# Attention-weighted sums as 64 by 64 tiles in a decoder kernel on eight cores

## Chip, cores and metric

The kernel runs on the 8 cores of one Trainium2 chip, with no exchange between them: each core computes one of the eight batch entries. The metric is the device time in microseconds of the slowest core, as the median of several runs.

## What is computed

One decoder layer with three blocks, each followed by a layer norm. Only the first matters here. In the reference it is (cut):

```python
def _L0_attn_ref(x, weight_qkv, weight_out):          # x: (8, 100, 1024), axes l, n, e
    qkv = jnp.einsum('lne,fe->lnf', x, weight_qkv)
    q, k, v = jnp.split(qkv, 3, axis=-1)              # 16 heads of 64, q scaled by 1/8
    attn = jnp.einsum('lnhd,mnhd->nhlm', q, k)        # over l, m = 0..7, for each of 100 n
    attn = jnp.where(causal, attn, -jnp.inf)
    attn = jax.nn.softmax(attn, axis=-1)
    out = jnp.einsum('nhlm,mnhd->lnhd', attn, v).reshape(l, n, e)
    return jnp.einsum('lne,fe->lnf', out, weight_out)
x = _layernorm(x + _L0_attn_ref(x, L0_attn_weight_qkv, L0_attn_weight_out), axis=-1)
```

The attention runs over the eight batch entries, separately for each of the 100 positions n. Cross attention to a context of 722 rows and a gated feed-forward block (4096 wide) follow; both work on the result of this one.

## The kernel before

Each engine has its own instruction order, written out by hand, and semaphores tie them together. One stream of weight blocks of up to 128 by 2048 numbers comes in through SP's queue, in a fixed order, into a ring of buffers `raw`; a block is asked for when the block that held its buffer has been used up. Matmul inputs that need it are split into a high and a low part (`hi` by ACT, L490; `lo` by DVE, L754). Others are multiplied as plain f32.

Keys and values are never formed. The query is carried through the key weights (`qt`, L1275), the scores come from the raw inputs `x` (L1290), and the softmax weights are applied to the raw inputs as well: the result `y` is multiplied with the value weights afterwards (L1377) and with the output weights (`dense("self_o", ...)`, its first rows L1192, L1196, L1199).

The positions come in 13 groups (NG) of GQ = 8. A group has GR = 64 rows in `x_grp` (8 positions by 8 batch entries). Two groups lie one above the other in the 128 partitions, so there are NT = 7 tiles t, the last with one group only. `prob_t[rows, t, :]` holds the softmax weights of a group: 64 rows by 128 (8 positions by 16 heads).

The weighted sums stand at L1349 to L1366. For each tile t, each half u of the features and each chunk i of 128 features, one matmul per group e takes `x_grp` (64 rows by 128 features) as weights and streams the 128 columns of `prob_t`. Group 0 uses rows 0 to 63 of the array and group 1 rows 64 to 127, and they write different banks (`y_bank`). The result is 128 features by 128 columns. That is 8 x 13 = 104 matmuls. Each half u signals `y_done`; ACT (L548) copies the banks of u = 0 and DVE (L880) those of u = 1 into `y`. From tile 2 on, PE waits for the copies of two tiles before. Tile 1 waits for the copies of the softmax weights and of the last keys.

Around it: before it PE multiplies context rows with the folded key weights (`keys("ctx_a", ...)`, L1170 to L1172). After it come the value weights (L1377): the first 64 records use up the first block. On SP, `x_own` is loaded after `y_done` reaches 14, and behind that the blocks of `self_o` from the third on, each when its buffer is free (`v_done`).

The lines quoted below are those of the stage.

Of the kernel before, what the change touches and what calls it, by code (L numbers as in the profile page):

```python
# [26 lines left out]
P = 128  # L27
# [5 lines left out]
DH = D // H  # L33
GQ = 8
NG = -(-N // GQ)
GR = GQ * NB
# [252 lines left out]
def place(nc):  # L289

    wanted, placed = [], {}

    def note(name, shape, dt, first=P_Q, last=P_MLP, at=None):
        if at is None:
            size = -(-int(np.prod(shape[1:])) * 4 // 64) * 64
            wanted.append((-size, name, first, last))

    Buffers(note)
    for less, name, first, last in sorted(wanted, key=lambda w: w[0]):
        size = -less  # L300
        at = -(-nc.sbuf_base // 64) * 64
        for a, b in sorted((a, b) for a, b, f, l in placed.values() if not (l < first or f > last)):
            if at + size > a and at < b:
                at = b
        placed[name] = (at, at + size, first, last)
        assert at + size <= nc.sbuf_usable_end, (name, at + size)

    def alloc(name, shape, dt, first=P_Q, last=P_MLP, at=None):
        return nc.alloc_sbuf_tensor_at(name, shape, dt, offset=placed[at or name][0])

    return Buffers(alloc)
# [33 lines left out]
def build(nc, blocks, xT, x_own, x_all, x_grp, w_kr, mod_a, mod_b, seg_rows, seg_keys, const, key_table, out):  # L345
    with ExitStack() as ctx:
        m = place(nc)
        bank = [ctx.enter_context(nc.psum_tensor(f"bank{i}", [P, MB], F32)) for i in range(8)]
# [21 lines left out]
        def qt_bank(j, e):  # L370

            return 4 + 2 * (j % 2) + e

        def y_bank(g, u):

            return 4 * (1 - g // 2 % 2) + 2 * u + g % 2
# [791 lines left out]
        def _(pe):  # L1168
            def three(dst, xh, xl, wh, wl, first, last):
                pe.matmul(dst, xh, wh, start=first, stop=False)  # L1170
                pe.matmul(dst, xl, wh, start=False, stop=False)  # L1171
                return pe.matmul(dst, xh, wl, start=False, stop=last)  # L1172
# [87 lines left out]
            for j in range(2 * HP):  # L1260
# [10 lines left out]
                for c in range(4):  # L1271
                    at = hp % 2 * D + (4 * half + c) * P
                    for e in range(2):
                        rows = slice(DH * e, DH * (e + 1))
                        ins = pe.matmul(bank[qt_bank(j, e)][:, c * N:(c + 1) * N], w[rows, at:at + P], m.qT[rows, hp, :], start=True, stop=True)  # L1275
# [22 lines left out]
            for kc in range(KC):  # L1298
                for c in range(LC):
                    for e in range(2):  # L1300
                        at = c * D + kc * P + DH * e
                        ins = pe.matmul(bank[2][DH * e:DH * (e + 1), kc * RR:(kc + 1) * RR], w[:, at:at + DH], m.w_kr[:, c, :],
                                        start=(c == 0), stop=(c == LC - 1))
# [35 lines left out]
            for t in range(NT):  # L1339
                n = min(2, NG - 2 * t)  # L1340
                pe.wait_ge(sem["s_prob"], 1 if t < 4 else 2)
                ins = pe.transpose(bank[t // 4][0:n * GR, t % 4 * P:(t % 4 + 1) * P],
                                   m.prob[:, 2 * t:2 * t + n, :].rearrange("p g k -> p (g k)"), ident)
# [6 lines left out]
            for t in range(NT):  # L1350
                n = min(2, NG - 2 * t)
                if t == 1:

                    pe.wait_ge(sem["p_dve"], 2)
                    pe.wait_ge(sem["key_act"], 4)
                    pe.wait_ge(sem["key_dve"], 4)
                for u in range(2):
                    if t >= 2:
                        pe.wait_ge(sem["y_dve" if u else "y_act"], 2 * t - 2)
                    for i in range(4):  # L1360
                        kc = 4 * u + i
                        for e in range(n):
                            rows = slice(GR * e, GR * (e + 1))
                            ins = pe.matmul(bank[y_bank(2 * t + e, u)][:, i * P:(i + 1) * P], m.x_grp[rows, t, kc * P:(kc + 1) * P],  # L1364
                                            m.prob_t[rows, t, :], start=True, stop=True)
                    ins.then_inc(sem["y_done"], 1)  # L1366

            pe.wait_ge(sem["y_act"], NG)
            for hp in range(HP):
                if hp % 2 == 0:  # L1370
                    w = whole(FIRST["self_v"] + hp // 2)
                for kc in range(KC):
                    if hp == 0 and kc == 4:
                        pe.wait_ge(sem["y_dve"], NG)
                    for e in range(2):
                        at = kc * 2 * P + hp % 2 * P + e * DH
                        ins = pe.matmul(bank[hp // 4][DH * e:DH * (e + 1), hp % 4 * N:(hp % 4 + 1) * N], w[:, at:at + DH],  # L1377
                                        m.y[:, kc, 2 * hp + e, :], start=(kc == 0), stop=(kc == KC - 1))
# [25 lines left out]
            for name, n, b0, done in (("uq", 4, 2, "uq_done"), ("qr", 2, 6, "qr_done")):  # L1404
                for j in range(n):
# [10 lines left out]
                    for c in range(QCC):  # L1416
                        t = slice(c * MB, (c + 1) * MB)
                        ins = three(bank[b0 + j][0:N, :], m.qch[:, c, :], m.qcl[:, c, :], hi[:, t], lo[:, t], c == 0, c == QCC - 1)
# [6 lines left out]
            for f in range(HP):  # L1425
# [7 lines left out]
                for i in range(2):  # L1433
                    for c in range(LC):
                        at = (2 * (f % 4) + i) * KVC + c * P
                        for e in range(2):
                            ins = pe.matmul(bank[f % 4][DH * e:DH * (e + 1), (LC * i + c) * N:(LC * i + c + 1) * N],  # L1437
                                            w[:, at + DH * e:at + DH * (e + 1)], m.qn_t[:, 2 * f + i, :], start=True, stop=True)
# [10 lines left out]
            for j in range(4):  # L1449
                w = whole(FIRST["fo"] + j)  # L1450
                for u in range(2):
                    for i in range(2):
                        kc = 2 * j + i
                        r = 32 * (kc % 4)
                        ins = pe.matmul(bank[6 + u][r:r + 32, :], m.a_rep[:, kc, 0:2 * RA], w[:, i * D + u * MB:i * D + (u + 1) * MB],
                                        start=(kc < 4), stop=(kc >= 4), skip_group_check=True)
# [3 lines left out]
            for f in range(NT):  # L1460
                n = min(2, NG - 2 * f)
# [6 lines left out]
                for i in range(n):  # L1468
# [4 lines left out]
                    ins = pe.transpose(b[0:RR, at:at + GK], m.win[:, 2 * f + i, KVC:ROW], con[0:GK, C_IDENT:C_IDENT + GK])  # L1473
# [19 lines left out]
            for hp in range(HP):  # L1493
                part = pe.matmul(bank[5][:, hp * RA:(hp + 1) * RA], m.wap[:, hp * P:(hp + 1) * P], con[:, C_SEL:C_SEL + RA],
                                 start=True, stop=True)
# [55 lines left out]
            for u in range(4):  # L1551
# [4 lines left out]
                for i in range(4):  # L1556
                    h = 4 * u + i
                    for c in range(LC):
                        at = (h % 8 * LC + c) * P
                        for e in range(2):  # L1560
                            ins = pe.matmul(bank[uv_bank[u]][DH * e:DH * (e + 1), i * N:(i + 1) * N], w[:, at + DH * e:at + DH * (e + 1)],
                                            m.lat[:, c, h, :], start=(c == 0), stop=(c == LC - 1))
# [6 lines left out]
            for f in range(4):  # L1569
# [4 lines left out]
                for i in range(2):  # L1574
                    for q in range(2):
                        at = (2 * i + q) * P
                        ec = 2 * f + i
                        ins = pe.transpose(bank[g_bank[f]][:, at:at + P], m.gt[:, q, ec * P:(ec + 1) * P], ident)
# [7 lines left out]
            for kc in range(KC):  # L1586
                ins = three(bank[3][0:N, 0:H * RA], m.xah[:, kc, :], m.xal[:, kc, :], m.gh[:, kc, :], m.gl[:, kc, :], kc == 0, kc == KC - 1)
# [21 lines left out]
            for c in range(4):  # L1609
# [3 lines left out]
                rows = slice(DH * (c % 2), DH * (c % 2 + 1))  # L1613
                for i in range(4):
                    hp = 4 * (c // 2) + i
                    ins = pe.matmul(bank[f_bank[c]][0:N, i * N:(i + 1) * N], m.q2_t[rows, hp, :], m.k2_t[rows, hp, :], start=True, stop=True)
# [44 lines left out]
            for c in (3, 2, 0, 1):  # L1661
                pe.wait_ge(sem["f_prob"], 4)
                for i in range(4):
                    ins = pe.transpose(bank[f_bank[c]][0:N, i * N:(i + 1) * N], m.fprob[:, c, i * N:(i + 1) * N], ident_n)
# [7 lines left out]
            for c in range(4):  # L1672
                for i in range(4):
                    h = 2 * (4 * (c // 2) + i) + c % 2
                    ins = pe.matmul(bank[4][0:MK, 0:N], m.z_tok[:, h, :], m.fprob_t[:, c, i * N:(i + 1) * N],
                                    start=(c == 0 and i == 0), stop=(c == 3 and i == 3))
# [132 lines left out]
```

## Time and profile before

| | |
|---|---|
| median of 3 runs | 421.84 us (421.0 to 423.05) |
| profiled execution, its time | 422.16 us |
| its span, slowest core (core 3) | 420.3 us |
| spans of the cores | 406.6 to 420.3 us |
| PE busy | 390.5 us (93%), 2983 matmul records and 2983 weight loads |
| DVE, ACT, POOL busy | 302.2, 238.8, 23.5 us |
| DMA | 120.67 MB, mean 287 GB/s |
| chain that ended last, by engine | PE 62%, DVE 17%, DMA 13%, ACT 5%, issue 3% |

The profile follows one execution on the slowest of its cores. PE is the engine of matmuls; PEld are its weight loads, which overlap them. Matmuls are pipelined, and the ends of their records are modelled, so the distance between starts tells more than the length of one. "issue" means that an engine stood and waited for nothing that the profile shows. Where a row names a core, it is of that core; otherwise it is of core 3.

### The profile page before, as it was taken

The page shows a single profiled execution, that of the slowest core. Times are in us where ns is not written, and L with a number is a line of the kernel's source. Part 1 is how long each engine was busy: PE and PEld are TensorE (multiplying, and loading weights), DVE is VectorE, ACT ScalarE, POOL GpSimd, SP SyncE. Part 2 cuts the span into 40 slices and gives each one's busy share as a digit, 9 for nine tenths or more (in the row PEclk, how much of TensorE's full clock was granted, in tenths as well). Part 3 has the DMA queues.
Part 4 walks back from the last instruction along what each step waited for, and adds up shares of the span by engine and source line. Part 5 has one row for each costly group of instructions (what it writes and reads, how often), then busy time and mean ns, then how long its engine had stood idle before and what let it go on. Part 6 is the DMA issues. An engine that isn't in the chain of part 4 may idle for free.

```text
span 420.3 us, 6970 instructions; the slowest of 8 cores (406.6 to 420.3 us)
## 1 busy us (share of the span) xinstructions
PE 390.5 (93%) x2983; PEld 298.7 (71%) x2983; DVE 302.2 (72%) x364; ACT 238.8 (57%) x271; POOL 23.5 (6%) x22
## 2 busy tenths in 40 slices
PE   6899698999999959999997899999999999999993
PEld 3568697999696747869775677767576766767672
DVE  1567349278695924455966899899698978989785
ACT  2557351164555323427636666896696685966760
POOL 0000000005001850000000000000000000000000
PEclk9699899999999988859999999999999999999998
DMA  7999999957999977994799999899789999999701
GB/s 137 311 333 327 319 348 322 337 228 222 264 338 346 306 224 241 315 345 145 210 301 317 338 350 341 291 342 314 260 313 313 335 340 347 345 340 350 289 0 39
DMA packets 18314, 120.67 MB, mean 287 GB/s; under 512 B 2415, under 2 KB 3008, under 8 KB 6076
## 3 DMA queue, kind: packets, MB, share of 16 engines
q1 hardware_dynamic: 17370, 117.92, 85.2%
q0 software_dynamic: 624, 1.33, 1.3%
q10 hardware_dynamic: 290, 0.98, 0.6%
q8 instruction: 23, 0.38, 0.4%
q14 instruction: 7, 0.06, 0.1%
HBM read 118.83 MB, written 1.39 MB: 286 GB/s over the span
## 4 chain that ended last, share of the span: by engine, by line
PE 62%; DVE 17%; DMA 13%; ACT 5%; issue 3%; SPq 0%; DVEq 0%; ACTq 0%
DMA raw<-blocks 13%; PE bank L1170 12%; PE bank L1172 12%; PE bank L1171 12%; DVE lo L754 11%; PE bank L1364 3%; ACT hi L490 3%; PE bank L1245 3%; PE bank L1484 3%; PE bank L1199 2%; PE bank L1437 2%; PE bank L1192 2%; PE bank L1531 1%; PE bank L1275 1%; PE bank L1506 1%
## 5 line engine op out<-in xcount | busy, mean ns | idle before, releaser
L754 DVE TENSOR_TENSOR lo<-raw,hi 128x2048 fp32r<-128x2048 f32 (+2 forms) x87 | 184.5, 2154 | 31.7 <-ACT hi L490 31.1
L490 ACT ACTIVATE hi<-raw 128x2048 fp32r<-128x2048 f32 (+2 forms) x87 | 153.2, 1794 | 41.3 <-DMA raw<-blocks 17.5
L1170 PE MATMUL bank<-hi,hh 128*100 128x512 f32 x128 | 51.1, 399 | 0.0
L1172 PE MATMUL bank<-lo,hh 128*100 128x512 f32 x128 | 50.3, 393 | 0.0
L1171 PE MATMUL bank<-hi,hl 128*100 128x512 f32 x128 | 50.2, 392 | 0.0
L1170 PEld LDWEIGHTS bank<-hi,hh 128*100 128x100 f32 x128 | 21.0, 164 | 9.1 <-DVE lo L754 0.9
L1172 PEld LDWEIGHTS bank<-lo,hh 128*100 128x100 f32 x128 | 21.0, 164 | 8.5
L1171 PEld LDWEIGHTS bank<-hi,hl 128*100 128x100 f32 x128 | 21.1, 165 | 7.7
L1170 PE MATMUL bank<-hi,acth 128*100 128x512 f32 (+1 forms) x68 | 26.0, 382 | 0.0
L1172 PE MATMUL bank<-lo,acth 128*100 128x512 f32 (+1 forms) x68 | 25.9, 380 | 0.0
L1171 PE MATMUL bank<-hi,actl 128*100 128x512 f32 (+1 forms) x68 | 25.8, 379 | 0.0
L1275 PE MATMUL bank<-qT,raw 64*128 64x100 f32 x256 | 16.3, 277 | 1.2 <-ACT qt L513 0.5
L1290 PE MATMUL bank<-qt,x_all 128*64 128x128 f32 x208 | 14.3, 295 | 3.3 <-DMA w_kr<-w_kr 3.3
L833 DVE COPY qt<-bank 128x400 f32<-128x400 f32 x16 | 13.6, 852 | 4.6 <-PE bank L1275 4.2
L1275 PEld LDWEIGHTS bank<-qT,raw 64*128 64x128 f32 x256 | 15.2, 187 | 2.3 <-ACT qt L513 1.1
L1290 PEld LDWEIGHTS bank<-qt,x_all 128*64 128x64 f32 x208 | 13.9, 151 | 3.5 <-DMA w_kr<-w_kr 3.5
L453 POOL DMA_INDIRECT win<-key_table,keyi x13 | 15.2, 1168 | 19.9 <-DMA key_table<-row 16.6
L513 ACT ACTIVATE qt<-bank 128x400 f32<-128x400 f32 x16 | 13.8, 860 | 4.0 <-PE bank L1275 3.6
L720 ACT ACTIVATE gate_s<-bank 100x512 f32<-100x512 f32 x8 | 4.7, 598 | 20.0 <-PE bank L1630 20.0
L1170 PE MATMUL bank<-kvh,hi 128*128 128x320 f32 x48 | 15.0, 313 | 0.0
L1172 PE MATMUL bank<-kvl,hi 128*128 128x320 f32 x48 | 14.8, 309 | 0.0
L1171 PE MATMUL bank<-kvh,lo 128*128 128x320 f32 x48 | 14.8, 309 | 0.0
(295 smaller groups left out, 668.2 us busy)
## 6 DMA issues: line engine op xcount, KB each, us to landing
raw<-blocks SPq DMA_DIRECT2D x93, 1024.0 KB, 10.2
raw<-blocks SPq DMA_DIRECT2D x8, 768.0 KB, 13.3
raw<-blocks SPq DMA_DIRECT2D x8, 512.0 KB, 12.1
x_grp<-x_grp SPq DMA_DIRECT2D x1, 3584.0 KB, 33.6
x_all<-x_all SPq DMA_DIRECT2D x1, 3200.0 KB, 22.6
b_raw<-mod_b SPq DMA_DIRECT2D x3, 256.0 KB, 6.5
key_table<-row ACTq DMA_DIRECT2D x1, 640.0 KB, 8.7
con<-const SPq DMA_DIRECT2D x1, 593.0 KB, 15.0
```

The lines of the kernel that those rows point to most:

```text
L453: pool.indirect_dma_start(out=m.win[:, g, :], out_offset=None, in_=key_table, in_offset=bass.IndirectOffsetOnAxis(ap=m.keyi[:, g:g + 1], a ...
L490: act.activation(m.hi[H_PLACE[i]][:, 0:w], m.raw[p][:, 0:w], ACT.Copy).then_inc(sem["w_hi"], 1)
L513: act.activation(m.qt[:, kc:kc + 4, :, 2 * hp], bank[qt_bank(j, 0)][:, 0:4 * N].rearrange("p (c n) -> p c n", n=N), ACT.Copy)\
L754: dve.tensor_tensor(m.lo[s][:, 0:w], m.raw[s][:, 0:w], m.hi[t][:, 0:w].bitcast(F32), ALU.subtract)\
L833: dve.tensor_copy(m.qt[:, kc:kc + 4, :, 2 * hp + 1], bank[qt_bank(j, 1)][:, 0:4 * N].rearrange("p (c n) -> p c n", n=N))\
L1170: pe.matmul(dst, xh, wh, start=first, stop=False)
L1171: pe.matmul(dst, xl, wh, start=False, stop=False)
L1172: return pe.matmul(dst, xh, wl, start=False, stop=last)
L1245: ins = pe.transpose(bank[b][0:width, i * N:(i + 1) * N], tok[:, at:at + width], ident_n)
L1275: ins = pe.matmul(bank[qt_bank(j, e)][:, c * N:(c + 1) * N], w[rows, at:at + P], m.qT[rows, hp, :], start=True, stop=True)
L1290: ins = pe.matmul(bank[t // 4][GR * e:GR * (e + 1), t % 4 * P:(t % 4 + 1) * P], m.x_all[:, kc, group(g) * NB:(group(g) + GQ) * NB], in_hea ...
L1364: ins = pe.matmul(bank[y_bank(2 * t + e, u)][:, i * P:(i + 1) * P], m.x_grp[rows, t, kc * P:(kc + 1) * P], m.prob_t[rows, t, :], start=Tru ...
```

## The change

Each matmul of the stage is cut in two by columns of the array. c = 0 takes the first 64 features of the chunk as weights and writes partitions 0 to 63 of the bank, c = 1 the other 64 and writes partitions 64 to 127. The moving columns are the same 128 of `prob_t` for both. So a chunk of a full tile is four matmuls on four tiles of 64 by 64, and in the last t it is two. Waits, signals, banks and copies stay.

```diff
@@ -1359,10 +1359,12 @@
                         pe.wait_ge(sem["y_dve" if u else "y_act"], 2 * t - 2)
                     for i in range(4):
                         kc = 4 * u + i
-                        for e in range(n):
-                            rows = slice(GR * e, GR * (e + 1))
-                            ins = pe.matmul(bank[y_bank(2 * t + e, u)][:, i * P:(i + 1) * P], m.x_grp[rows, t, kc * P:(kc + 1) * P],
-                                            m.prob_t[rows, t, :], start=True, stop=True)
+                        for c in range(2):
+                            for e in range(n):
+                                rows, cols = slice(GR * e, GR * (e + 1)), slice(DH * c, DH * (c + 1))
+                                ins = pe.matmul(bank[y_bank(2 * t + e, u)][cols, i * P:(i + 1) * P],
+                                                m.x_grp[rows, t, kc * P + DH * c:kc * P + DH * (c + 1)],
+                                                m.prob_t[rows, t, :], start=True, stop=True)
                     ins.then_inc(sem["y_done"], 1)
```

On PE, the first three tiles before; a row is a line of the kernel, the output's and the inputs' names, the output's shape, and how many in a row:

```order
L1364 MATMUL bank<-prob_t,x_grp 128x128 [waits p_act,x_grp_loaded]
L1364 MATMUL bank<-prob_t,x_grp 128x128 x15
L1364 MATMUL bank<-prob_t,x_grp 128x128 [waits key_dve,key_act,p_dve]
L1364 MATMUL bank<-prob_t,x_grp 128x128 x15
L1364 MATMUL bank<-prob_t,x_grp 128x128 [waits y_act]
L1364 MATMUL bank<-prob_t,x_grp 128x128 x7
```

and the same piece with the change:

```order
L1365 MATMUL bank<-prob_t,x_grp 64x128 [waits p_act,x_grp_loaded]
L1365 MATMUL bank<-prob_t,x_grp 64x128 x31
L1365 MATMUL bank<-prob_t,x_grp 64x128 [waits key_dve,key_act,p_dve]
L1365 MATMUL bank<-prob_t,x_grp 64x128 x31
L1365 MATMUL bank<-prob_t,x_grp 64x128 [waits y_act]
L1365 MATMUL bank<-prob_t,x_grp 64x128 x15
```

Nothing has moved; between the same waits there are twice as many matmuls with half as many output rows. The program's length grows by 208 matmuls, each of them two passes with a weight load each.

On PE, the end of the stage and the first product with the value weights, with the change (before, the first three rows had x3, none and x3 with 128x128, and the others were the same at L1377):

```order
L1365 MATMUL bank<-prob_t,x_grp 64x128 x7
L1365 MATMUL bank<-prob_t,x_grp 64x128 [waits y_dve]
L1365 MATMUL bank<-prob_t,x_grp 64x128 x7
L1379 MATMUL bank<-y,raw_54 64x100 [waits raw_loaded_4,y_act]
L1379 MATMUL bank<-y,raw_54 64x100 x7
L1379 MATMUL bank<-y,raw_54 64x100 [waits y_dve]
```

The last tile has 16 matmuls in place of 8, and what stands behind it is unchanged.

## Rows read from the trace of the kernel before

**Rows 1.** Spans of the cores, two of the eight.

```profile
core 0: 419.4 us, clock 0.964
...
core 3: 420.3 us, clock 0.956
```

**Rows 2.** Chain that ended last, 82 to 109 us: start us, us, what.

```profile
82.25 12.70 PE bank L1364 x208
94.95 2.92 PE bank L1377 x64
...
97.89 5.66 DMA raw<-blocks
...
103.58 1.92 ACT hi L490
...
105.53 2.46 DVE lo L754
```

**Rows 3.** The stage's line L1364: duration ns min/median/max, starts; who waited for it.

```profile
L1364 PE MATMUL bank<-prob_t,x_grp x208: 272/272/373, 82.2 to 94.7; 64*128 64x128 f32 x104
...
  DVE y L880: 3.9, 7
  ACT y L548: 3.7, 6
```

**Rows 4.** Timeline, ACT and DVE in the stage: start us, us, what [idle before <-releaser].

```profile
86.97 1.08 ACT L548 ACTIVATE y<-bank 128x512 f32<-128x512 f32 x2 [0.70 <-PE bank L1364]
87.86 1.29 DVE L880 COPY y<-bank 128x512 f32<-128x512 f32 x2 [0.50 <-PE bank L1364]
88.75 1.09 ACT L548 ACTIVATE y<-bank 128x512 f32<-128x512 f32 x2 [0.70 <-PE bank L1364]
```

**Rows 5.** Timeline of PE, other plain f32 stretches.

```profile
57.14 2.03 PE L1302 MATMUL bank<-w_kr,raw 128*64 128x64 f32 x64
59.01 5.41 PE L1290 MATMUL bank<-qt,x_all 128*64 128x128 f32 x80
...
188.79 2.05 PE L1531 MATMUL bank<-wprob_t,win 80*128 80x128 f32 x16
```

**Rows 6.** Lines L1302 and L1377, and L1455 in the timeline of PE.

```profile
L1302 PE MATMUL bank<-w_kr,raw x64: 219/222/222, 57.1 to 59.0; 128*64 128x64 f32 x64
L1377 PE MATMUL bank<-y,raw x256: 249/249/300, 94.9 to 105.8; 128*64 128x100 f32 x128
164.23 3.67 PE L1455 MATMUL bank<-raw,a_rep 128*32 128x512 f32 x32
```

**Rows 7.** The page: busy engines, and the DMA queue of instructions (packets, MB, share).

```profile
PE 390.5 (93%) x2983; PEld 298.7 (71%) x2983; DVE 302.2 (72%) x364; ACT 238.8 (57%) x271; POOL 23.5 (6%) x22
...
q8 instruction: 23, 0.38, 0.4%
```

**Rows 8.** Timeline of PE on core 4, behind the end of L1302.

```profile
61.05 1.03 PE L1290 MATMUL bank<-qt,x_all 128*64 128x128 f32 x8 [1.05 <-issue]
```

**Rows 9.** Core 4: busy us by window, clock, DMA share; queue q8 in 58.5 to 58.8.

```profile
53.80:59.80 6.00, 6.00 (x136) 6.00 (x133) 5.29 (x3) 4.51 (x4) 0.00 (x0) 1.00 1.12 373
...
q8 instruction: 1, 0.02, 20.0%
```

**Rows 10.** Core 3: windows; PE, PEld, DVE, ACT, POOL, then clock, DMA share, GB/s.

```profile
82.60:89.80 7.20, 7.20 (x134) 7.20 (x132) 4.66 (x11) 4.38 (x9) 0.00 (x0) 1.00 1.00 376
89.80:97.30 7.50, 7.50 (x134) 7.38 (x132) 5.82 (x18) 5.41 (x8) 0.00 (x0) 1.00 0.18 61
```

**Rows 11.** Core 3: queue q8 in 83.6 to 83.9, 90.0 to 90.2, 98.6 to 98.8.

```profile
q8 instruction: 1, 0.02, 28.4%
...
q8 instruction: 1, 0.02, 28.7%
...
q8 instruction: 1, 0.02, 37.4%
```

**Rows 12.** Waits of PE on core 3: total us, times, longest us.

```profile
PE bank L1437 <- issue: 4.9, 6, 1.9
```

## Prediction

> **What bounds the kernel now.** I read the cores first. The slowest core is number 3; its span of 420.3 us goes with a time of 422.16 us, so 1.9 us lie around the span, and core 0 of the same die is next with 419.4 us [rows 1]. The sum below is made against this execution; the median of the runs, 421.84 us, lies 0.32 us lower.
>
> Then the chain that ended last, around the changed line [rows 2]. All 208 records of L1364 are on it for 12.70 us, then the first part of L1377 for 2.92 us. After that comes a weight block (5.66 us by DMA), its split on ACT and DVE, and the product with the output weights. The block could not be asked for before L1377 had freed a buffer. So what the stage gains or loses moves everything behind it by the same amount: PE, the free buffer, the transfer. The stage has no slack.
>
> Who waits in the stage? Not PE: it is busy throughout [rows 3]. ACT and DVE empty a tile's banks in 1.08 and 1.29 us, and start on the next tile 1.8 us after the last (86.97 and 88.75 us for ACT), when PE has it ready; they wait 3.7 and 3.9 us for PE in all [rows 3, 4]. A somewhat faster PE would not be held up by them.
>
> **How long a matmul takes.** Each f32 matmul of the code is two records (two passes): 104 became 208. Untiled, with 128 moving columns, they start 112 ns apart: 16 records in 2.05 us, of which the last lasts 0.28 us [rows 5]. In L1364 the two row halves work at once: 208 records in 12.7 us are 61 ns each. Counted in steps, the six full tiles make 96 steps with both halves at work, and the last tile, which holds one group, 16 with one: 112 steps by 112 ns are 12.5 us. With halves by columns it is the same: 80 records of L1290, 64 in pairs and 16 alone, take 5.41 us, so (5.41 - 0.27) / 48 = 107 ns to a step [rows 5]. A tile of 64 columns is thus not through with its 128 moving columns sooner than one of 128.
>
> **The change part by part.** It removes 104 matmuls (208 records and as many weight loads) and adds 208 (416 and 416). Waits, banks, copies and DMAs stay; the count behind each wait doubles.
>
> Streaming: if four tiles work at once, 384 records make 96 steps, and the last tile, now two column halves, makes 32 / 2 = 16 steps. That is 112 steps again. At 109 ns, between the 107 of L1290 and the 112 of L1364, they take 12.2 to 12.3 us. **Gain: 0.3 us.** Between 0 (steps stay at 112 ns) and 0.6 us (107 ns).
>
> That four can be at work is not shown for 64 by 64, but for 128 by 32. A record of L1455 has 512 moving columns, at the pace above some 430 ns, yet 32 of them are through in 3.67 us, 115 ns each: four at once [rows 6]. The program gives it several matmuls for two strips before the next two strips come up, so the engine must let later tiles pass earlier ones. I take it for granted here and price the opposite as a rival.
>
> Issue: the engine must take up 832 instructions in 12.25 us, 14.7 ns each. The densest stretch shown is L1302: 64 records and 64 loads in 2.03 us, 15.9 ns each with the last one's 0.22 us, 14.4 ns without [rows 5, 6]. It is short; the longest dense one, L1377, ran 512 instructions at 21.4 ns each, and there the moving columns set the pace [rows 6]. So 14.7 ns is at the edge of what is shown. Bounds: no cost, or 21.4 ns for each of 832, which is 17.8 us (+5.1 us). I take no cost, since L1302 is the nearest by form.
>
> **Instruction supply** is the term that decides. The instructions themselves come by DMA: 23 packets of queue q8 for 2 x 2983 records, about 256 to a packet [rows 7]. On core 4, the dense L1302 is followed by a hole: PE stops in the middle of L1290 for 1.05 us, with "issue" as the cause [rows 8]. The packet had started at about 58.7 us, took 20.0% of 16 engines' 0.3 us, 0.96 us, and PE resumed at 61.05 us, some 1.5 us after landing [rows 9]. Counting 256 instructions back from the hole, PE entered that block at about 53.8 us (136 + 133 records to 59.8 us) [rows 9]. So the packet for the next block is asked for when a block is entered, and with the DMA engines full (share 1.12 there) it took 7.2 us until it could be used. A block that is used up sooner than its successor arrives stops PE.
>
> On core 3, counted on in blocks of 256 from the same place of the program (134 + 132 records in each of the next two [rows 10]), PE enters new blocks at about 82.6, 89.8 and 97.3 us, and packets start at about 83.7, 90.1 and 98.7 us [rows 11]. A window's count takes in what straddles its edges and leaves out the waits that are instructions of their own. With the change a block lasts 256 x 14.7 ns = 3.8 us, and the boundaries come at 82.6, 86.4, 90.2 and 94.0 us. Step by step:
> - The block needed at 86.4 is the packet of 83.7: 28.4% of 4.8 us is 1.4 us, plus 1.5 us, ready at 86.6. **0.2 us late.**
> - The next is asked for at 86.4 to 86.6, needed at 90.4. The DMA engines are full until 90 us (share 1.00 up to 89.8) and mostly idle behind that (0.18 in the next 7.5 us) [rows 10]. A latency as on core 4 gives 93.8; a start as soon as the engines fall idle, at 90.2, plus 1.0 and 1.5 us, gives 92.7. I take the latter, the nearer row in place and time. **2.3 us late** (bounds 0 and 3.4).
> - The third is asked for at 92.7 with idle engines, where packets started 0.3 to 1.4 us behind the boundary [rows 10, 11]; with 1.3 + 1.0 + 1.5 it is ready at 96.5, needed at 96.5. **Nothing** (bound: 7.2 - 3.8 = 3.4 us late, with core 4's latency once more).
>
> Sum: 422.16 - 0.3 + 0.2 + 2.3 = **424.4 us** against this execution, and 424.1 us against the median. Since the third boundary can only cost, I put 424.2 us. L1377 behind it gets its blocks later too, but it uses one up in 5.5 us, and only its first 64 records are on the chain.
>
> The Trainium skill (Runtime: NRT & Kernel Launch, Instruction fetch mechanics) says that refills of 256 instructions are fetched while the last are executed, and that crossing from one to the next is mostly hidden. By that rule the sum would stop at 421.9 us, which is rival A; the hole on core 4 speaks against it for a dense stretch.
>
> **Rivals.** *A, supply keeps up.* If packets in the stage come as early as the one at 90.1 us (0.3 us behind its boundary), no boundary stops PE: 422.16 - 0.3, or 421.5 us against the median. For it: no hole in the present stage, and core 3 shows none after L1302, where its 80 records of L1290 follow without a break [rows 5]. Against: the DMA engines are full in the first 8 us. Chance 0.28.
>
> *B, only two tiles at once.* Tiles of one row half might share the path of the moving data. Then 416 records go in pairs: 208 steps by 109 ns are 22.7 us, +10 us: 432 us. L1455 with four strips on the same rows speaks against. 0.08.
>
> *C, issue is the limit.* At 21.4 ns per instruction +5.1 us: 427 us. It decides from 17.8 ns upward (12.7 us + 2.1 us over 832). 0.10.
>
> *D, faster.* Core 3 also stands for 4.9 us in L1437 with "issue" as the cause, 1.9 us at most at once [rows 12]. If that depends on where in a block the instructions lie, 832 - 416 more of them ahead may move it away: 422.16 + 2.2 - 4.9 = 419.5 us, or 417 us with A. It would have to go on core 0 too, which ends at 419.4 us [rows 1]. Or a 64 by 64 tile is through with its columns in half a step, and the stage takes 6.4 us: 415.8 us. Against it stand the steps of L1290, which are no shorter with 64 columns [rows 5]. Chance of D in both ways 0.08. The Trainium skill (TensorEngine Tiling (Array Packing), Theoretical Speedup) gives up to 2x for each dimension of 64 or less; that speaks of matmuls that are small by themselves, and here large ones are cut.
>
> *Forecast*, supply costs 1 to 4 us: 0.46.
>
> **How the numbers follow.** A measurement of this kernel can tell about 0.5% (2.1 us) from no change. The forecast's own range is 422.8 to 426 us; I put 0.08 of its 0.46 below 423.9 us, which is within 0.5%. Same is A with this, 0.28 + 0.08 = 0.36; slower is the rest of the forecast with B and C, 0.38 + 0.08 + 0.10 = 0.56; faster is D, 0.08. The range of 8 in 10 leaves out D and B and the far end of C: 421.0 to 428.0 us.
>
> **What would show it.** In the changed profile: L1365 with 416 records and idle time before it put down to "issue", one hole of 2 to 3 us in its middle and next to none elsewhere, q8 packets some 4 to 6 us apart; between the holes four records to 109 ns. The stage then takes 14 to 16 us. A stage of 12.3 us without holes would mean A; about 23 us with two records at a time, B; a steady 17 to 21 ns per instruction without holes, C. L1437 without its stall on cores 0 to 3 would mean D. The prediction is wrong if the stage takes more time and the end does not move with it.

## The result, and the profile after

The changed kernel takes 428.11 us (median of 4 runs, 426.59 to 438.89), the kernel before on the same chip 421.99 us (421.0 to 423.05). The ratio is 1.0108, with a 95% interval of 1.0062 to 1.0153: the change costs 4.6 us, between 2.6 and 6.5. Two of the four values, 428.82 and 438.89 us, are of disturbed (slow) runs: the median holds them, while the ratio, and what is called undisturbed below, leaves such runs out. The profiled execution took 426.59 us; the slowest core is now number 7.

The spans, which answer to [rows 1]:

```profile
core 0: 411.7 us, clock 0.975
...
core 3: 415.1 us, clock 0.965
...
core 7: 424.8 us, clock 0.950
```

The chain that ended last, on core 7 from 80 us (start us, us, what), against [rows 2]:

```profile
80.27 3.87 PE bank L1365 x136
84.14 0.83 issue
84.97 3.72 PE bank L1365 x128
88.69 2.20 issue
90.89 3.94 PE bank L1365 x128
94.89 1.55 PE bank L1365 x24
```

The stage is still on the chain from end to end, but now in three pieces with two standstills between them. The groups of core 7 (line, engine, operation, tile, shape, count, then busy us, mean ns of one, then idle us before them and its cause), against [rows 3]:

```profile
L1365 PE MATMUL bank<-prob_t,x_grp 64*64 64x128 f32 x416 | 13.1, 271 | 3.1 <-issue 3.0
L1365 PEld LDWEIGHTS bank<-prob_t,x_grp 64*64 64x64 f32 x416 | 12.2, 133 | 4.0 <-issue 4.0
```

And PE's timeline of the stage on cores 3 and 7:

```profile
80.29 7.66 PE L1365 MATMUL bank<-prob_t,x_grp 64*64 64x128 f32 x264
90.15 5.26 PE L1365 MATMUL bank<-prob_t,x_grp 64*64 64x128 f32 x152 [2.20 <-issue]
95.33 3.91 PE L1379 MATMUL bank<-y,raw 128*64 128x100 f32 x86
```

```profile
80.20 3.94 PE L1365 MATMUL bank<-prob_t,x_grp 64*64 64x128 f32 x136
84.97 3.72 PE L1365 MATMUL bank<-prob_t,x_grp 64*64 64x128 f32 x128 [0.83 <-issue]
90.89 5.53 PE L1365 MATMUL bank<-prob_t,x_grp 64*64 64x128 f32 x152 [2.20 <-issue]
```

Both holes lie where a block of 256 instructions ends: behind 136 records, and behind 128 more (264). Each record has one weight load, and counted over the program the holes stand behind PE's weight loads number 844 and 972; the stage begins behind number 708. The second hole is on all eight cores (1.6 to 2.8 us), the first is 0.3 to 0.8 us on five of them, 0.2 us on cores 2 and 3, and absent on core 5. Between the holes 128 records and 128 loads take 3.72 us, 14.5 ns to an instruction. On core 7 the packet of instructions (queue q8) that belongs to the second hole started at 88.6 us, though its block had been entered at 85.0:

```profile
q8 instruction: 1, 0.02, 19.0%
```

(queue q8 in 88.5 to 88.8 us: 19.0% of 0.3 us on 16 engines is 0.9 us, so it had landed at 89.5, and PE went on at 90.9, 1.4 us later.) The page counts 25 packets in place of 23 [rows 7].

The stage, from the first record of L1365 to the first of L1379, took 12.7 us on every core before. Now it takes 14.2 to 17.5 us, on the mean of the cores 16.1 us, so it costs 3.4 us. Two things in these profiles needed experiments: whether the holes are supply, and what the standstills of L1437 [rows 12] do. They are gone from cores 0 to 3 and stand on cores 4 to 7 instead (L1439 now, core 7):

```profile
PE bank L1439 <- issue: 6.0, 6, 1.9
```

### The profile page after: what moved, and what is told of

Its sections match the earlier page's. It is cut to its first block, busy times and chain, and to the rows that moved or that the text cites. A ratio compares the mean times of both kernels' runs of the same rounds, so it can differ in the third digit from the quotient of the medians.

```text
span 424.8 us, 7386 instructions; the slowest of 8 cores (411.7 to 424.8 us)
## 1 busy us (share of the span) xinstructions
PE 391.8 (92%) x3191; PEld 299.3 (70%) x3191; DVE 302.9 (71%) x364; ACT 238.9 (56%) x271; POOL 22.5 (5%) x22
## 4 chain that ended last, share of the span: by engine, by line
PE 60%; DVE 19%; DMA 12%; ACT 4%; issue 4%; SPq 0%; DVEq 0%; ACTq 0%
DVE lo L754 12%; DMA raw<-blocks 12%; PE bank L1170 12%; PE bank L1172 12%; PE bank L1171 12%; PE bank L1365 3%; PE bank L1245 3%; PE bank L1486 3%; PE bank L1199 2%; ACT hi L490 2%; PE bank L1439 2%; PE bank L1192 2%; PE bank L1533 1%; PE bank L1275 1%; PE bank L1508 1%
## 5 line engine op out<-in xcount | busy, mean ns | idle before, releaser
L1290 PE MATMUL bank<-qt,x_all 128*64 128x128 f32 x208 | 15.3, 310 | 3.1 <-DMA w_kr<-w_kr 3.1
L1290 PEld LDWEIGHTS bank<-qt,x_all 128*64 128x64 f32 x208 | 14.9, 161 | 3.2 <-DMA w_kr<-w_kr 3.2
L833 DVE COPY qt<-bank 128x400 f32<-128x400 f32 x16 | 13.6, 849 | 4.7 <-PE bank L1275 4.2
L1365 PE MATMUL bank<-prob_t,x_grp 64*64 64x128 f32 x416 | 13.1, 271 | 3.1 <-issue 3.0
L453 POOL DMA_INDIRECT win<-key_table,keyi x13 | 14.1, 1086 | 22.1 <-DMA key_table<-row 18.9
L1365 PEld LDWEIGHTS bank<-prob_t,x_grp 64*64 64x64 f32 x416 | 12.2, 133 | 4.0 <-issue 4.0
```

The costliest lines, as they stand in the source:

```text
L453: pool.indirect_dma_start(out=m.win[:, g, :], out_offset=None, in_=key_table, in_offset=bass.IndirectOffsetOnAxis(ap=m.keyi[:, g:g + 1], a ...
L833: dve.tensor_copy(m.qt[:, kc:kc + 4, :, 2 * hp + 1], bank[qt_bank(j, 1)][:, 0:4 * N].rearrange("p (c n) -> p c n", n=N))\
L1290: ins = pe.matmul(bank[t // 4][GR * e:GR * (e + 1), t % 4 * P:(t % 4 + 1) * P], m.x_all[:, kc, group(g) * NB:(group(g) + GQ) * NB], in_hea ...
L1365: ins = pe.matmul(bank[y_bank(2 * t + e, u)][cols, i * P:(i + 1) * P], m.x_grp[rows, t, kc * P + DH * c:kc * P + DH * (c + 1)], m.prob_t[r ...
```

## The experiments

### Both kernels again

No edit; the changed kernel was timed and profiled again, and the kernel before profiled again.

> The changed kernel once more, for the size of the effect and for what moves between executions. If the change costs its stage (+3.4 us on the mean of the cores, 12.7 to 16.1 us from the first record of L1365 to the first of L1379) and nothing else, the ratio to the kernel before is 1.007 to 1.009. If the whole 4.6 us between the fastest runs is its doing, it is 1.010 to 1.012. Supply theory: the hole behind weight load 972 is there again on all eight cores, 1.5 to 2.8 us. The standstills of L1439 (L1437 before), which sat on cores 0 to 3 before and on cores 4 to 7 with the change: if the change moved them, they are on cores 4 to 7 again; if they fall by chance on one die or the other, they can be on either.

> The kernel before once more, profiled on the same chip. Supply theory: no hole in L1364, stage 12.7 us on all cores. Standstills of L1437: on cores 0 to 3 again if they belong to that kernel, on either die if by chance. Wait of PE ahead of L1578: 1.0 to 5.5 us on the cores before; the mean was 2.3 us before and 3.9 us with the change. If it is noise of the weight stream it comes out at 3 to 4 us in one of these profiles without the change as well.

Measured: ratio 1.0194 (1.0104 to 1.0284), on a chip on which the kernel before spread from 423.7 to 444.0 us; the two intervals share 1.0104 to 1.0153, and it says no more. The stage takes 14.2 to 17.5 us again (mean 15.9), with a hole behind load 972 on all eight cores (1.6 to 2.8 us). In the kernel before it is 12.7 us on all cores, without a hole in the stage.

The standstills of L1437 are on cores 4 to 7 in this profile of the kernel before; core 4:

```profile
PE bank L1437 <- issue: 6.0, 6, 1.7
```

So one and the same program has them on one die or on the other, at the same place (about weight loads 1413 to 1431). The change did not move them. (In the changed kernel again they are on cores 4 and 5, with 1.0 us on core 6.) The wait ahead of L1578 came out at 0.9 to 7.0 us here, which spans all that was seen with the change.

### DMA engines free in the stage

```diff
-            for k in range(FIRST["self_v"], FIRST["self_o"] + 2):
+            for k in range(FIRST["self_v"], FIRST["self_o"]):
+                load(k)
+            sp.wait_ge(sem["y_done"], 2 * NT)
+            for k in range(FIRST["self_o"], FIRST["self_o"] + 2):
                 load(k)
```

> The changed kernel with one wait more: SP asks for the first two blocks of self_o (2 MB) only when the stage is over (y_done at 14), so the DMA engines run empty some 5 us earlier, at about 84 to 85 us in place of 90. The stage's own instructions are the same. Supply theory: the packet of instructions asked for at the boundary at about 84 to 86 us finds free engines, starts within 1.5 us and is usable 4 us after it was asked for, so the hole behind weight load 972 shrinks from 1.6 to 2.8 us to under 0.7 us, and the stage takes 12.3 to 13.5 us. Rival (the holes belong to the tiles or to the number of instructions taken up, not to DMA): the stage keeps its 14 to 17.5 us and its hole. End to end: the two blocks land 6 to 10 us later; if the chain behind the stage has room for that, the ratio to the kernel before falls to 0.998 to 1.004; if not, it is up to 1.015.

PE's timeline on core 0, and its windows (PE, PEld, DVE, ACT, POOL, then clock, DMA share, GB/s):

```profile
80.43 12.45 PE L1368 MATMUL bank<-prob_t,x_grp 64*64 64x128 f32 x416
```

```profile
84.20:88.70 4.50, 4.50 (x176) 4.50 (x172) 3.56 (x6) 2.52 (x6) 0.00 (x0) 1.00 0.05 13
```

The same 416 records run without one break, in 12.38 us from start to start, on all eight cores. The DMA share is 0.05 from 84.2 us on, where the change has 0.9 and more up to some 87 us, and the packets started at 84.4 and 88.7 us, 0.3 and 1.1 us behind their boundaries. The number of instructions, the tiles, the banks and the waits of PE are those of the change. This takes the rival apart: with less traffic of weight blocks the same tiles and instructions leave no hole, so **the holes hang on that traffic**. That they are late instructions, and nothing else that the traffic might slow, is what the next experiment adds. It also gives the pure price of the four tiles: 12.38 us against 12.70, a gain of 0.32 us.

The end lost more than the stage gained: ratio 1.0305 (1.0209 to 1.0401), above what I had allowed. PE stood 3.6 to 7.0 us at the start of `self_o`, here on core 4:

```profile
PE bank L1195 <- ACT oh L556: 7.0, 1, 7.0
```

The profile names ACT's last split; the two blocks that it and DVE work on had only been asked for after the stage. The chain behind the stage has no room for that. Three cores also have a hole further on, where L1382 (L1379 in the change) crosses a boundary: 1.8 us on core 2, 1.5 on core 7, 0.3 on core 4.

### The boundary moved by half a block

```diff
+            for i in range(32):
+                pe.matmul(bank[7][0:N, 0:1], m.idle[:, 0:N], m.idle[:, N:N + 1], start=True, stop=True)
```

> The changed kernel with 32 matmuls of one moving column more at the very start, on the zeroed buffer, where PE has 2.8 us to wait: 128 instructions, half a block, so every later boundary comes 64 weight loads earlier in the program. Supply theory: no hole behind the places that were weight loads 844 and 972; holes sit 64 records earlier, at the places that were 908 and 1036 (numbers 972 and 1100 of this kernel counted with the filler), together 1.5 to 5 us. Rival (holes belong to a place in the stage, a tile, a bank or a wait): they stay at the old places, which are numbers 908 and 1036 here. The standstills of L1439: if they hang on the place in a block, they move or go; if they hang on what else goes on at 150 us, they stay at the same place of the program.

Core 0:

```profile
87.02 5.69 PE L1367 MATMUL bank<-prob_t,x_grp 64*64 64x128 f32 x200
94.67 8.66 PE L1367 MATMUL bank<-prob_t,x_grp 64*64 64x128 f32 x216 [1.96 <-issue]
```

The hole now stands behind record 200 of the stage in place of 264, on all eight cores: the same count of instructions from the start of the program, another tile, chunk and bank. **So the holes belong to the places where a block of instructions ends.** This one is 2.0 to 3.1 us long. At number 1100 hardly anything was lost (0.23 us at most), so one hole in place of the two that I expected. The standstills of L1439 kept their place in the program (64 numbers later): they do not hang on the place in a block. A miss: the filler was not free. Its 64 records of one moving column took 6.7 us at the start (on core 0 the first 50 started 88 ns apart, the last dozen, at half the clock, 167 ns), and the first product began 5.1 us later, at 15.07 us in place of 9.94 on the mean of the cores. Its two undisturbed runs took 442.1 and 442.6 us (423.7 to 429.4 us for the kernel before); where the rest of that comes from was not followed.

### How dense, and when

Four kernels, each profiled once. In the first the columns of the array stay whole and each matmul is cut by its moving columns; the second does each matmul of the kernel before twice; the third and fourth make the change for some tiles only.

```diff
-  bank[...][:, i * P:(i + 1) * P], m.x_grp[rows, t, kc * P:(kc + 1) * P], m.prob_t[rows, t, :]
+  for c in range(2): half = slice(DH * c, DH * (c + 1)); at = slice(i * P + DH * c, i * P + DH * (c + 1))
+  bank[...][:, at], m.x_grp[rows, t, kc * P:(kc + 1) * P], m.prob_t[rows, t, half]
```

> The stage of the kernel before, with each matmul cut in two by its moving columns (64 and 64) in place of the array's columns: 416 records, 832 instructions as in the change, the same waits and banks, but two row halves of 128 columns as before, no 64 by 64 tile. At the pace of L1302 (64 records of 64 moving columns in 2.03 us, 63 ns to a step of two) 224 steps take 14.1 us, at half of L1364's 112 ns 12.5 us, 15 to 17 ns to an instruction. Supply theory: a hole behind weight load 972 (where a block of 256 instructions ends) of 0.8 to 2.8 us on most cores, and the stage takes 14 to 17 us. Rival (the holes belong to the 64 by 64 tiles): none above 0.3 us, and the stage takes 12.5 to 14.1 us.

```profile
79.10 25.22 PE L1366 MATMUL bank<-prob_t,x_grp 64*128 64x64 f32 x416
```

My pace was wrong by a factor of two: a record with 64 moving columns starts every 56 ns, as one with 128 does. So this kernel was not dense (its stage takes 25.15 us on five cores and up to 26.4 on the others, which end it at the lower clock), and says nothing on the rival. What it says of the weight loads is taken up below.

> The stage of the kernel before with each of its 104 matmuls done twice into the same place: 832 instructions as in the change, but at half the pace, since PE has 224 steps of 112 ns to do, 25.1 us; a block of 256 instructions lasts 7.2 to 7.8 us. Supply theory: a packet asked for when a block is entered was usable 5.9 us later in the change on core 3, so no hole in the stage above 0.5 us, and 25.0 to 25.6 us for it. Rival (what counts is how many instructions the stage has): holes of 1.6 us or more behind weight load 972 here too, 27 us or more.

```profile
79.34 25.27 PE L1365 MATMUL bank<-prob_t,x_grp 64*128 64x128 f32 x416
```

As many instructions as in the change, 25.2 us on all cores, and no hole. The count alone makes no hole.

```diff
-                        for c in range(2):
+                        for c in range(2 if t < 3 else 1):      # x_split_last: t >= 4
```

> The change for tiles t = 0 to 2 alone: 192 records in fours, 27 ns each, then 112 of the form before at 61 ns. The boundary at weight load 844 is reached 3.7 us after the stage's start, the next (972) not before 5.6 us later (64 dense records behind 844 and... 56 dense ones to record 192, 1.5 us, and 72 at 61 ns, 4.4 us: 5.9 us). Supply theory: usable 5.5 to 6.0 us after the boundary as in the change, so a hole at 972 of 0 to 0.8 us in place of 1.6 to 2.8 us, and the stage takes 12.5 to 13.5 us. Rival (hole from a full count or from tiles): as in the change, 14.5 us or more.

> The change for tiles t = 4 to 6 alone. The first 128 records take 7.8 us as before, then 160 at 27 ns. The boundary at weight load 844 comes 8.3 us after the stage's start, when the DMA engines are nearly through with the weight blocks; the next (972) 3.5 us later. Supply theory: the packet is asked for at about 88.5 us on a core that starts the stage at 80.3, and the engines fall idle at about 90, so it is usable between 91 and 92.7 us and needed at 92.0: a hole of 0 to 0.8 us though this piece is as dense as the change. The stage takes 12.2 to 13.3 us. Rival (density alone, whatever the DMA engines do): a block lasts 3.5 us here as in the change, so 1.6 to 2.8 us at 972, and 14 us or more.

With the first tiles split, 0 to 0.5 us are lost behind load 972 and 0 to 1.1 us behind 844, where the block is as dense as in the change; the stage takes 13.0 to 13.9 us. With the last tiles split it takes 12.74 us on every core. Core 0 (timeline, then windows):

```profile
80.76 12.81 PE L1367 MATMUL bank<-prob_t,x_grp 64*128 64x128 f32 x288
```

```profile
88.30:91.80 3.50, 3.50 (x132) 3.50 (x127) 2.50 (x4) 1.98 (x5) 0.00 (x0) 1.00 0.13 54
```

The block between loads 844 and 972 is used up in 3.7 us here, nearly as fast as the 3.5 us that it takes without a hole in x_late_o, with the DMA share at 0.13, and nothing is lost. So neither count nor density alone makes a hole. It takes a dense block whose successor is asked for while the weight stream fills the engines.

### A later wait, its control, and a third comparison

The first two have the edit of x_late_o with `y_done` at 9, on the changed kernel and on the kernel before.

> The changed kernel with SP's first two blocks of self_o asked for after y_done 9 (just behind weight load 972, 8 us into the stage) in place of 14, a candidate that keeps the stage free of holes without delaying the blocks so long. Supply theory: the packets asked for at about 84 and 88 us find free DMA engines, no hole in L1365 above 0.5 us, the stage takes 12.4 to 12.9 us. With y_done 14 PE then stood 3.6 to 7.0 us at the start of self_o; the blocks come 4 us sooner here, so 0 to 3 us. Ratio to the kernel before 0.998 to 1.006. If the two blocks collide with the third packet instead, a hole of 1 to 3 us comes behind weight load 1100 and the stage takes 13.5 to 15.5 us.

> The control: the same wait in the kernel before (y_done 9 is reached some 8 us into its stage). It has no hole to lose, so its stage stays at 12.7 us, and what the later blocks cost at the start of self_o shows alone: 0 to 3 us, ratio 1.000 to 1.007, and at least as much as in x_late_o9.

> The changed kernel on the same chip as these, to set the end-to-end size beside the stage's. If the change costs its holes alone, 3.4 us, the ratio is 1.006 to 1.010; with the 4.6 us between the fastest runs of the first comparison 1.010 to 1.012; the second comparison gave 1.0194 with 1.0104 to 1.0284. The hole behind 972 is there on all eight cores.

These ran on a chip that granted most cores 0.81 of TensorE's clock in this stretch. The undisturbed runs are few: 432.1 to 434.1 us for the kernel before (five), 435.4 us for x_late_o9 (one), 430.5 and 432.9 us for its control, 437.7 and 435.0 us for the changed kernel. There is no interval with them, so they say little end to end. For the stage the profiles say more. On the two cores of x_late_o9 with the full clock it takes 12.38 and 13.09 us (a hole of 0.49 us behind load 1100), and PE's wait for ACT's last split at `self_o` is 0.4 us at most. The six others take 14.87 us without a hole. In the control the stage takes 12.70 us on two cores and 15.14 to 15.15 us on the six at 0.81, none with a hole, and that wait is 2.6 and 0.7 us on the two fast ones. Whether this version is as fast as the kernel before stays open; nothing here says that it is faster.

The changed kernel at that clock, core 0:

```profile
84.11 8.90 PE L1365 MATMUL bank<-prob_t,x_grp 64*64 64x128 f32 x264
93.49 0.37 PE L1365 MATMUL bank<-prob_t,x_grp 64*64 64x128 f32 x4 [0.47 <-issue]
```

A block lasts 4.2 us here in place of 3.5, and the holes behind 972 are 0.5 to 1.8 us (mean 0.8), which fits the supply: a slower PE needs the next block later. The stage takes 15.6 to 16.2 us, and 18.2 us on core 7, against 15.15 us in the control at that clock.

### Half of the moving columns

```diff
-    bank[...][cols, i * P:(i + 1) * P], ..., m.prob_t[rows, t, :]
+    wide_c = P if t < 2 else DH
+    bank[...][cols, i * P:i * P + wide_c], ..., m.prob_t[rows, t, 0:wide_c]
```

> The change with only 64 of the 128 moving columns from tile 2 on, so half of y is left out there: it separates what sets the step of 109 ns to four records, the 128 moving columns or the weight loads of 64 columns. Cutting the moving columns of 128-column tiles in x_half_columns left a record at 60 ns, so I expect the loads: 27 ns to a record from tile 2 on, holes and stage as in the change, 14 to 17 us. If the moving columns set it: 14 to 20 ns to a record in the stretches between holes, and a block would last 1.8 to 2.6 us, so holes of 3 us or more.

I expected the loads to set the pace, and it is the columns: on core 0, at the same 0.81 of the clock, 16 records take 0.267 us in place of 0.525 us, 16.7 ns each in place of 32.8. The hole answers to it:

```profile
81.64 6.76 PE L1366 MATMUL bank<-prob_t,x_grp 64*64 64x128 f32 x264
91.21 2.50 PE L1366 MATMUL bank<-prob_t,x_grp 64*64 64x64 f32 x128 [2.80 <-issue]
94.94 1.03 PE L1366 MATMUL bank<-prob_t,x_grp 64*64 64x64 f32 x24 [1.23 <-issue]
```

Behind 972 it is 2.5 to 3.3 us (mean 2.8) against a mean of 0.8 in x_after_third on the same chip, and core 0 has a third one behind 1100. The faster PE takes up its instructions, the longer it waits for the next packet. This kernel leaves out half of `y` from tile 2 on, so it serves for the stage alone.

## Why the prediction was right or wrong

The case forecast came about (slower, by the supply of instructions). Against its median before, 421.84 us, it put the change at +2.4 us (424.2 us), and the ratio says +4.6 us (426.4 us), inside the range of 421.0 to 428.0 us; the median of all four runs, 428.11 us, lies 0.1 us above it. So the direction was right, and the forecast size is half of the measured one. By the prediction's own steps, with each core's loads counted against the unbroken stage of x_late_o:

| step | forecast us | measured us, mean of the 8 cores (range) |
|---|---|---|
| streaming, four tiles at once | -0.3 | -0.32 |
| first boundary (load 844) | +0.2 | +0.55 (0 to 1.06) |
| second boundary (972) | +2.3 | +2.39 (1.82 to 2.98) |
| third boundary (1100) | 0 | +0.04 (0 to 0.29) |
| TensorE's clock behind the hole | not in the sum | +0.78 (0 to 1.67) |
| stage | +2.2 | +3.44 |

- **The place, the cause and nearly the size of the holes were right.** The packet of core 7 for the second one took 0.9 us and was usable 1.4 us after landing, where I had put 1.0 and 1.5. I had it start when the DMA engines fall idle, 8.0 us after the start of the stage (90.2 against 82.2). On core 7 it was 8.4 us (88.6 against 80.2), and the share fell from 0.94 to 0.11 there:

```profile
85.00:88.60 3.60, 3.60 (x128) 3.45 (x128) 1.62 (x4) 2.02 (x4) 0.00 (x0) 1.00 0.94 380
88.60:90.90 2.30, 0.10 (x6) 0.01 (x2) 1.23 (x2) 0.15 (x1) 0.00 (x0) 1.00 0.11 42
```

- **The first boundary was mis-sized** (0.2 us for 0.55): it was worked out from one core. The packets for it start up to 2.1 us after their block is entered, with full engines, and the range over eight cores (0 to 1.06 us) holds the 0.2.
- **The step that failed is one that was missing:** the clock behind a standstill, which was no term of the sum. On cores 0, 1, 2 and 6 TensorE ran at the lower of its two levels (1.2 in place of 2.4 GHz) for about 3 us at or after the second hole. Core 0, windows from 89.5 us:

```profile
89.50:90.50 1.00, 1.00 (x36) 1.00 (x40) 0.00 (x0) 0.04 (x1) 0.00 (x0) 1.00 0.00 0
90.50:93.50 3.00, 3.00 (x68) 3.00 (x64) 1.29 (x2) 1.04 (x2) 0.00 (x0) 0.52 0.02 5
93.50:94.50 1.00, 1.00 (x33) 1.00 (x28) 0.00 (x0) 0.97 (x2) 0.00 (x0) 0.74 0.00 0
```

  PE goes on at full clock for a microsecond (36 records), then at half, with 23 records to a microsecond, and then at full again. That costs these four cores 1.5 to 1.7 us and the others nothing. On cores 2 and 6 the level had fallen some 0.3 us before PE went on. The Trainium skill (TensorE: Matmul & The Clock Gate, HAM oscillation) describes it for a wait on data: after the wait the next matmuls run at half clock. Here it came with a wait of 2.2 to 2.8 us for instructions, and not on core 3, which stood just as long. In x_after_again four cores have it and in x_fill32 five (one of these loses 2.9 us by it); in x_fill32 core 1 stood 2.8 us and kept the full clock:

```profile
95.90:99.00 3.10, 3.10 (x112) 3.10 (x116) 1.27 (x2) 1.49 (x3) 0.00 (x0) 1.00 0.15 59
```

  No core has it in the stages without a hole of the kernel before, x_late_o, x_twice and x_split_last, but core 3 of x_half_columns has it from 102.0 us on, in the middle of an unbroken stretch. So the standstill is not the only thing that brings it, and which cores are hit is not shown.
- **Rival A** (supply keeps up) is refuted for this kernel, and its price was exact: x_late_o shows its stage of 12.3 us as 12.38. The rule of the Trainium skill beside it (Runtime: NRT & Kernel Launch, Instruction fetch mechanics: crossing to the next block is mostly hidden) holds for the stage of the kernel before, for x_twice and for x_split_last, and fails for the dense stretch beside full DMA engines, as it does for L1290 on six cores of the kernel before (0.3 to 1.0 us).
- **Rival B** (two tiles at once) fell: four records to 109 ns. **Rival C** (issue) fell: 13.6 ns to an instruction between the starts of 128 records in x_late_o, and 8.3 ns in x_few_columns.
- **Rival D** needs care. Its sign, cores 0 to 3 without the standstills of L1437, came true, and D did not: the other die has them, in the kernel before as well. I had taken for a place in a block what falls on either die.
- The stage's 3.4 us lie within the 2.6 to 6.5 us measured end to end. The 1.2 us between it and the 4.6 are not settled. Averaged over its cores, the profile of the change spans 418.7 us; three profiles without a hole in the stage (the kernel before twice, x_split_last) span 413.4, 416.7 and 416.4 us, 415.5 in the mean. That is 3.2 us. One more hole lies outside the stage: behind load 1356, at the end of the product with the value weights, on cores 2 and 6 of the change, where the kernel before has none; on core 2 PE went from it straight into `self_o`. It is 0.25 us on the mean of the cores, and the prediction put nothing there.

```profile
107.72 1.28 PE L1379 MATMUL bank<-y,raw 128*64 128x100 f32 x25 [1.04 <-issue]
```

## What to carry to other kernels

A cut that keeps the work and doubles the instructions is paid for in instruction supply: divide the instructions of a dense stretch by 256, see how long a block lasts (3.5 to 3.7 us here), and look at what fills the DMA engines when the next one is asked for. If blocks last that short beside a full weight stream, each boundary can cost up to 3 us, and behind a standstill of 2 us some cores lose 1.5 to 1.7 us more at the lower clock. Price every term over all cores, and look at two executions of the same kernel before taking a standstill for a property of the program.

## What the runs showed of the hardware that I had not expected

- Weights of 128 columns set a pace of their own. In two row halves a record starts every 56 ns with 128 moving columns (the unsplit tiles of x_split_last) and with 64 (x_half_columns). With weights of 64 columns in four tiles, halving the moving columns halves the time (32.8 to 16.7 ns at 0.81 of the clock). By these rates the 128 weight columns and the 128 moving columns were both at their limit in the kernel before, and in the change only the moving columns are. The filler of x_fill32 fits: with 100 weight columns and one moving column a record started every 88 ns at the full clock and every 167 ns at half. The Trainium skill (TensorE: Matmul & The Clock Gate, LDWEIGHTS (loading the stationary operand)) has the time of a load depend on its columns and not its rows. As to the columns the traces agree (56 ns a record with 128 in two tiles, 16.7 ns with 64 in four); the rows were 64 in both, so of them they say nothing.
- An instruction stream of PE can run at 8.3 ns to an instruction (16 records and 16 loads in 0.267 us) until its block is used up.
- The latency of a packet of instructions beside full DMA engines is no constant: with full engines packets started up to 2.1 us behind the entry of their block ahead of the first boundary, 2.9 to 4.0 us ahead of the second, and on core 4 of the kernel before 4.9 us. In x_split_last some started up to 0.5 us before the count of records puts the boundary, so the moment of asking is not known more closely than that. What decides all this is not shown.
